# Chunk 2's first-layer products into the opening, chunk 3's first layer a step earlier

## The chip, the cores and the metric

The kernel runs on one core of one Trainium2 chip. The metric is the device time of one execution in microseconds (us); lower is better. A program on this chip has five engines with instruction queues of their own: TensorE (PE: products; PEld is its weight load), VectorE (DVE), ScalarE (ACT), GpSimd (POOL) and SyncE (SP), which here issues most DMAs.

## The reference

Two sequences of 1024 tokens with 256 features, float32, go through four layers, each with a residual. Every sequence picks its own weights by an id.

```python
x = x + L0(x)   # h = relu(x @ W1 + b1); a = h @ W2 + b2   (256 -> 64 -> 256)
                # y = x + a;  LayerNorm(y) * gamma + beta
x = x + L1(x)   # expert and shared gated FFN: (gelu(x @ Wi0) * (x @ Wi1)) @ Wo, 256 -> 1024 -> 256,
                # mixed by a softmax gate of the first token of the sequence
x = x + L2(x)   # x @ W.T + bias
x = x + L3(x)   # gelu(x @ W1 + b1) @ [W2 | We] + [b2 | be]
```

## The kernel before

The 2048 tokens are four chunks of 512 (0 and 1 are the first sequence, 2 and 3 the second). Activations lie with features on partitions, `xs[:, c]` for chunk c. Chunks 0 and 1 are written out, chunks 2 and 3 run in a loop on every engine.

The large layers split each float32 operand into a high and a low half and form a product of three passes (`product3`, L375 to L377). Layer 1 has 16 steps per chunk, 8 with the expert's weights and 8 with the shared ones. Step s has an up-group of 12 passes into one of two pairs of PSUM banks, then a down-group of 6 passes for step s - 2. Between them ScalarE takes gelu (L698), VectorE multiplies (L838), ScalarE copies the high half (L702) and VectorE forms the low half (L846). The weights come in pieces: a DMA into one of four raw slots, the high half by ScalarE (`upper_half`, L664), the low half by GpSimd (`lower_halves`, L295). A slot is loaded anew when its piece is split.

Layer 0 of a chunk is a chain over engines: `l0_hidden` (products, L389), `l0_relu_c` (ScalarE, L642), `l0_adapted` (products, L420), `l0_add` (VectorE adds the tokens, L771), `l0_tile_stats` and `l0_moments` (VectorE, L776 and L781), `l0_deviation` (ScalarE's square root, L654), `l0_normalize` (VectorE, L788), `l0_turn` (eight TensorE transposes, L434), `l0_finish` (VectorE, L796). Beta is added to x beforehand by `l0_add_beta` (ScalarE, L648). ScalarE's square root and its gelu need different tables, and a table load (`ACT_TABLE_LOAD`) stands before each change.

Chunk 0's layer 0 is the opening; it has forms of its own (`first_tokens`, `first_adapted`, `first_deviation`, L812), its beta is added by GpSimd (L341), and TensorE has dummies there (`keep_busy`, L396, products of a zeroed tile). Layer 0 of chunks 1 to 3 is woven into the 16 steps of chunk 0's layer 1 by hand-written tables, `WOVEN` on TensorE and ScalarE and `WOVEN_FIRST` and `WOVEN` on VectorE: a step's number gives what follows that step (on VectorE's first table, what stands before the step's lower half). `NF` is 8 and `S1` 16. Each engine works strictly in its written order, and semaphores join them. `first_up` (L469 to L475) is step 0's up-group; it waits for the first weight piece and for ScalarE's copy of x1 (L682).

Of the kernel before, what the change touches and what calls it, by code (L numbers as in the profile page):

```python
# [29 lines left out]
ALU = mybir.AluOpType  # L30
# [3 lines left out]
P = 128  # L34
NB, SEQ, D = 2, 1024, 256
# [59 lines left out]
def build(nc, x, x_tok, ids, l0_c, l1_e, l1_s, g0, g1,  # L95
          l2_w, l2_b, l3_w, l3_we, l3_b1, l3_bo, out):
    with ExitStack() as ctx:
# [60 lines left out]

        l0_h_ps = [ps[:, n, 0:TPB * P] for n in (0, 4, 4, 5)]
        l0_first = [ps[:, n, 0:D] for n in (2, 3, 6, 7)]  # L160
        l0_a_ps = [ps[:, n:n + KB, :] for n in (2, 6, 6, 4)]
        l0_t_ps = [ps[:, n:n + KB, :] for n in (0, 6, 4, 4)]
# [12 lines left out]
        l0_norm, l0_t, l0_x1 = (sem("l0_" + n) for n in ("norm", "t", "x1"))  # L175
        first_a, first_x, first_beta = sem("first_a"), sem("first_x"), sem("first_beta")
        hi_act = sem("hi_act")
# [19 lines left out]
        def _(sp):  # L197
# [42 lines left out]
            load_first(1)  # L240
            load_x_tok(1)
            load_first(2)
            load_l0(1, read_id(LANG + 1, l0_c.shape[0]))
            load_x(2)
            load_first(3)
            load_x_tok(2)
# [34 lines left out]
        def _(pool):  # L281
# [55 lines left out]

            pool.wait_ge(l0_h, 1)
            pool.wait_ge(first_x, 1)
            for k in range(KB):  # L340
                pool.tensor_scalar(xs[:, 0, k], xs[:, 0, k], l0c[:, 0, L0_BETA + k:L0_BETA + k + 1], None,  # L341
                                   ALU.add).then_inc(first_beta, 1)
            lower_halves(Q_E0, el, eh)
# [28 lines left out]
        def _(pe):  # L372
# [6 lines left out]
            def l0_hidden(c):  # L379
                b = c // CPB  # L380
                pe.wait_ge(x_landed[c], 16)
                pe.wait_ge(l0_landed[b], 16)
                if c == 2:
                    pe.wait_ge(l0_relu, KB * 2)
                if c == 3:
                    pe.wait_ge(l0_x1, KB * 3)
                for k in range(KB):
                    for h in range(KB):
                        mm = pe.matmul(l0_h_ps[c][h * A:(h + 1) * A], l0c[:, b, L0_W1 + k * A:L0_W1 + (k + 1) * A],  # L389
                                       xs[:, c, k, h * TPB * P:(h + 1) * TPB * P], start=(k == 0), stop=(k == KB - 1))  # L390
                mm.then_inc(l0_h, 1)

            def keep_busy(n, cols=P):

                for _ in range(n):
                    pe.matmul(ps[:, 5, 0:cols], warm[:], warm[:, 0:cols], start=True, stop=True)  # L396

# [17 lines left out]
            def l0_adapted(c, tiles=range(NT)):  # L415
                if c == 2:
                    pe.wait_ge(l0_z, KB)
                for n in tiles:
                    pe.wait_ge(l0_relu, KB * c + n // TPB + 1)
                    mm = pe.matmul(l0_a_ps[c].rearrange("p k (h d) -> p (k h) d", d=D)[:, n],  # L420
                                   h0[:, c, n * P:(n + 1) * P], l0c[0:A + 1, c // CPB, L0_W2:L0_W2 + D],
                                   start=True, stop=True)
                    if n % TPB == TPB - 1:
                        mm.then_inc(l0_a, 1)

            def l0_turn(c):
                if c == 1:
# [3 lines left out]
                for n in range(NT):  # L431
                    pe.wait_ge(l0_norm, NT * c + n + 1)
                    for k in range(KB):
                        mm = pe.transpose(l0_t_ps[c][:, k, n * P:(n + 1) * P], z[:, c, n, k * P:(k + 1) * P], ident[:])  # L434
                        if n == NT - 1:
                            mm.then_inc(l0_t, 1)
                    if c == 0:
                        keep_busy(1, A)


            WOVEN = {0: [(l0_adapted, 1, range(TPB, NT))], 1: [(l0_hidden, 2)], 3: [(l0_adapted, 2)], NF - 1: [(l0_turn, 1)],
                     NF + 2: [(l0_turn, 2)], NF + 4: [(l0_hidden, 3)], NF + 5: [(l0_adapted, 3)], S1 - 1: [(l0_turn, 3)]}


# [10 lines left out]
            keep_busy(2)  # L455
            l0_turn(0)
            l0_adapted(1, range(TPB))
            keep_busy(2)

# [42 lines left out]
            def l1_dn(i, s):  # L502
                wh, wl = (eh, el) if s < NF else (sh, sl)
                acc, j = (acc_a, s) if s < NF else (acc_b, s - NF)
                if is_chunk(i, 0) and s == 0:
                    pe.wait_ge(l0_relu, KB * 3)
                if is_chunk(i, 0) and s == NF:
# [81 lines left out]
            def layer1_second():  # L589

                for s in range(S1):
# [3 lines left out]
                    if s == GATE_STEP + 1:  # L595
                        pe.wait_ge(l1_mul, S1 + GATE_STEP)
                        gate_out(0)
                    l1_up(1, s, 0)
                    if s < LAG:
                        l1_dn(0, S1 - LAG + s)  # L600
                    else:
                        l1_dn(1, s - LAG)
# [35 lines left out]
        def _(act):  # L638
# [6 lines left out]
            def l0_add_beta(c):  # L645
                act.wait_ge(l0_h, c + 1)
                for k in range(KB):
                    last = act.activation(xs[:, c, k], xs[:, c, k], ACT.Identity,  # L648
                                          bias=l0c[:, c // CPB, L0_BETA + k:L0_BETA + k + 1])
                last.then_inc(l0_xb, 1)  # L650
# [15 lines left out]
            def x3_upper(c):  # L666
                act.wait_ge(x3_ready, c + 1)
                act.activation(x3h[:], xs[:, bass.ds(c, 1)].rearrange("p c k t -> p (c k) t"), ACT.Copy).then_inc(x3_hi, 1)

            act.dma_start(ids_s[:], ids[:]).then_inc(ids_landed, 16)  # L670
            act.dma_start(xs[:, 0], x[0]).then_inc(x_landed[0], 16)
            act.wait_ge(eps_ready, 1)
            act.activation(scrap[:], eps[:], ACT.Sqrt)
            l0_relu_c(0)
            first_deviation(0)
            first_deviation(1)
            upper_half(0)
            l0_relu_c(1, [0])
            upper_half(1)
            for k in range(KB):  # L680
# [4 lines left out]


            WOVEN = {0: [(upper_half, 3), (l0_add_beta, 1)], 1: [(l0_relu_c, 2), (upper_half, 4)],
                     2: [(upper_half, 5), (l0_add_beta, 2)], 3: [(upper_half, 6)], 4: [(upper_half, 7)],
                     5: [(upper_half, Q_S)], 6: [(l0_deviation, 1), (l0_deviation, 2), (upper_half, Q_S + 1)],
                     NF + 4: [(upper_half, Q_S + 7), (l0_relu_c, 3), (l0_add_beta, 3)], S1 - 1: [(l0_deviation, 3)]}  # L690
            WOVEN.update({s: [(upper_half, Q_S + s - 5)] for s in range(NF - 1, NF + 4)})

# [68 lines left out]
        def _(dve):  # L761
# [4 lines left out]
            def l0_add(c, k):  # L766
# [3 lines left out]
                zk = z[:, c, k * TPB:(k + 1) * TPB].rearrange("p h d -> p (h d)")  # L770
                dve.tensor_tensor(zk, l0_a_ps[c][:, k], zk, ALU.add).then_inc(l0_z, 1)  # L771

# [18 lines left out]
            def l0_finish(c):  # L791

                dve.wait_ge(*((first_beta, KB) if c == 0 else (l0_xb, c)))
                for k in range(KB):
# [20 lines left out]
            for k in range(KB):  # L815
# [6 lines left out]
                           5: [(l0_tile_stats, 2, 0)], 6: [(l0_tile_stats, 2, 1), (l0_moments, 2)],  # L822
                           NF + 5: [(l0_add, 3, 0)], NF + 6: [(l0_add, 3, 1)], S1 - 1: [(l0_tile_stats, 3, 1)]}
            WOVEN = {0: [(l0_add, 1, 1)], 2: [(l0_moments, 1)], 4: [(l0_add, 2, 1)],
                     NF - 2: [(l0_normalize, 1)], NF - 1: [(l0_normalize, 2)], NF: [(l0_finish, 1)],
                     NF + 2: [(l0_finish, 2)], NF + 6: [(l0_tile_stats, 3, 0)],
                     S1 - 1: [(l0_moments, 3), (l0_normalize, 3)]}

# [241 lines left out]
```

## Time and profile before

| | us |
|---|---|
| timed runs, median of 3 (lowest, highest) | 397.6 (397.08, 397.9) |
| the profiled execution | 396.58 |
| its span, first to last instruction | 394.8 |
| TensorE busy | 387.4 (98%) |
| VectorE, ScalarE, GpSimd busy | 201.6, 173.9, 106.5 |
| granted TensorE clock, mean | 1.00 |

The span is what the trace shows; the execution has 1.8 us around it. TensorE's busy time is nearly the span, so the views that matter are what it waits for and what it is busy with. In the timeline an instruction's length includes what it overlaps with its neighbours (a pass of 512 columns is 0.39 long, but passes follow each other every 0.23); in the chain of waits each instant is counted once. Float32 products and transposes appear as two passes each.

### The profile page before, as it was taken

The page shows a single profiled execution, that of the slowest core. Times are in us where ns is not written, and L with a number is a line of the kernel's source. Part 1 is how long each engine was busy: PE and PEld are TensorE (multiplying, and loading weights), DVE is VectorE, ACT ScalarE, POOL GpSimd, SP SyncE. Part 2 cuts the span into 40 slices and gives each one's busy share as a digit, 9 for nine tenths or more (in the row PEclk, how much of TensorE's full clock was granted, in tenths as well). Part 3 has the DMA queues.
Part 4 walks back from the last instruction along what each step waited for, and adds up shares of the span by engine and source line. Part 5 has one row for each costly group of instructions (what it writes and reads, how often), then busy time and mean ns, then how long its engine had stood idle before and what let it go on. Part 6 is the DMA issues. An engine that isn't in the chain of part 4 may idle for free.

```text
span 394.8 us, 5072 instructions
## 1 busy us (share of the span) xinstructions
PE 387.4 (98%) x1744; PEld 317.9 (81%) x1744; DVE 201.6 (51%) x320; ACT 173.9 (44%) x260; POOL 106.5 (27%) x78
## 2 busy tenths in 40 slices
PE   8999999988999999999999999999999999999996
PEld 6778888767878888888888888888888888888885
DVE  2764685264776675565533323576533332366522
ACT  2775646533245333554322333564522343465542
POOL 1744344730991699902000000500200000000000
PEclk9999999999999999999999999999999999999999
DMA  7865222100242123000100000000100000000101
GB/s 226 319 191 172 83 80 90 48 23 0 72 130 81 40 81 95 1 0 2 53 0 2 0 0 2 0 3 0 53 0 0 0 0 0 0 0 0 53 2 53
DMA packets 10453, 19.27 MB, mean 49 GB/s; under 512 B 3778, under 2 KB 5058, under 8 KB 10434
## 3 DMA queue, kind: packets, MB, share of 16 engines
q1 hardware_dynamic: 10288, 18.50, 14.6%
q10 hardware_dynamic: 146, 0.52, 0.4%
q8 instruction: 11, 0.18, 0.2%
q14 instruction: 8, 0.07, 0.1%
HBM read 16.92 MB, written 2.10 MB: 48 GB/s over the span
## 4 chain that ended last, share of the span: by engine, by line
PE 96%; DVE 2%; ACT 1%; issue 1%; DVEq 0%
PE ps L375 30%; PE ps L377 30%; PE ps L376 29%; PE ps L420 1%; PE ps L389 1%; PE ps L434 1%; PE ps L447 1%; DVE z L788 1%; PE ps L402 1%; PE ps L396 0%; PE ps L412 0%; DVE hid L838 0%; ACT L654 0%; ACT hh L702 0%; PE ps L556 0%
## 5 line engine op out<-in xcount | busy, mean ns | idle before, releaser
L838 DVE TENSOR_TENSOR hid<-ps,hid 128x512 f32<-128x512 f32 x64 | 44.2, 690 | 96.2 <-PE ps L377 84.4
L702 ACT ACTIVATE hh<-hid 128x512 fp32r<-128x512 f32 x64 | 40.4, 632 | 98.5 <-DVE hid L838 98.5
L846 DVE TENSOR_TENSOR hl<-hid,hh 128x512 fp32r<-128x512 f32 x64 | 56.2, 879 | 35.2 <-ACT hh L702 34.6
L698 ACT ACTIVATE hid<-ps 128x512 f32<-128x512 f32 x64 | 38.2, 596 | 57.8 <-PE ps L377 57.7
L938 DVE TENSOR_TENSOR hl<-hid,hh 128x512 fp32r<-128x512 f32 x32 | 23.4, 730 | 35.4 <-ACT hh L732 35.4
L375 PE MATMUL ps<-x1h,eh 128*128 128x512 f32 x96 | 37.6, 392 | 0.0
L377 PE MATMUL ps<-x1l,eh 128*128 128x512 f32 x96 | 37.4, 390 | 0.0
L376 PE MATMUL ps<-x1h,el 128*128 128x512 f32 x96 | 37.4, 389 | 0.0
L375 PE MATMUL ps<-x1h,sh 128*128 128x512 f32 x96 | 37.3, 389 | 0.0
L376 PE MATMUL ps<-x1h,sl 128*128 128x512 f32 x96 | 37.3, 389 | 0.0
L377 PE MATMUL ps<-x1l,sh 128*128 128x512 f32 x96 | 37.3, 389 | 0.0
L725 ACT ACTIVATE hid<-ps,l3b 128x512 f32<-128x512 f32 x32 | 22.1, 690 | 32.8 <-PE ps L377 32.7
L375 PE MATMUL ps<-x3h,l3h 128*128 128x512 f32 x64 | 25.2, 394 | 0.0
L375 PE MATMUL ps<-hh,l3h 128*128 128x512 f32 x64 | 25.1, 392 | 0.0
L377 PE MATMUL ps<-x3l,l3h 128*128 128x512 f32 x64 | 24.9, 389 | 0.0
L377 PE MATMUL ps<-hl,l3h 128*128 128x512 f32 x64 | 24.9, 389 | 0.0
L376 PE MATMUL ps<-x3h,l3l 128*128 128x512 f32 x64 | 24.9, 389 | 0.0
L377 PE MATMUL ps<-hl,eh 128*128 128x512 f32 x64 | 24.9, 389 | 0.0
L377 PE MATMUL ps<-hl,sh 128*128 128x512 f32 x64 | 24.9, 389 | 0.0
L375 PE MATMUL ps<-hh,eh 128*128 128x512 f32 x64 | 24.9, 389 | 0.0
L376 PE MATMUL ps<-hh,el 128*128 128x512 f32 x64 | 24.9, 389 | 0.0
L375 PE MATMUL ps<-hh,sh 128*128 128x512 f32 x64 | 24.9, 389 | 0.0
(135 smaller groups left out, 761.9 us busy)
## 6 DMA issues: line engine op xcount, KB each, us to landing
raw<-l_e SPq DMA_DIRECT2D x16, 384.0 KB, 3.1
raw<-l_s SPq DMA_DIRECT2D x8, 384.0 KB, 3.1
out<-xs SPq DMA_DIRECT2D x8, 256.0 KB, 2.1
raw<-l_w SPq DMA_DIRECT2D x8, 224.0 KB, 2.4
xs<-x SPq DMA_DIRECT2D x3, 512.0 KB, 4.9
z<-x_tok SPq DMA_DIRECT2D x3, 512.0 KB, 6.5
xs<-x ACTq DMA_DIRECT2D x1, 512.0 KB, 3.3
g0s<-g SPq DMA_DIRECT2D x1, 512.0 KB, 6.0
```

Of the source, the lines that this page charges most:

```text
L375: pe.matmul(to, wh, xh, start=start, stop=False)
L376: pe.matmul(to, wl, xh, start=False, stop=False)
L377: return pe.matmul(to, wh, xl, start=False, stop=stop)
L389: mm = pe.matmul(l0_h_ps[c][h * A:(h + 1) * A], l0c[:, b, L0_W1 + k * A:L0_W1 + (k + 1) * A], xs[:, c, k, h * TPB * P:(h + 1) * TPB * P], ...
L402: mm = pe.matmul(l0_first[n][:, k * P:(k + 1) * P], xs[:, 0, k, n * P:(n + 1) * P], ident[:], start=False, stop=False)
L420: mm = pe.matmul(l0_a_ps[c].rearrange("p k (h d) -> p (k h) d", d=D)[:, n], h0[:, c, n * P:(n + 1) * P], l0c[0:A + 1, c // CPB, L0_W2:L0_W ...
L698: act.activation(hid[:, s % 2], up[s % 2][:, 0], ACT.Gelu_apprx_tanh).then_inc(l1_gelu, 1)
L702: act.activation(hh[:, slot(i, s)], hid[:, s % 2], ACT.Copy).then_inc(l1_hi, 1)
L725: act.activation(hid[:, j % 2], up[j % 2][:, 0], ACT.Gelu, bias=l3b1[:, j:j + 1]).then_inc(l3_gelu, 1)
L838: dve.tensor_tensor(hid[:, s % 2], up[s % 2][:, 1], hid[:, s % 2], ALU.mult).then_inc(l1_mul, 1)
L846: dve.tensor_tensor(hl[:, slot(i, s)], hid[:, s % 2], hh[:, slot(i, s)].bitcast(F32), ALU.subtract).then_inc(l1_split, 1)
L938: dve.tensor_tensor(hl[:, slot(i, S1 + j)], hid[:, j % 2], hh[:, slot(i, S1 + j)].bitcast(F32), ALU.subtract).then_inc(l3_split, 1)
```

## The change

`l0_hidden(2)` goes from step 1 into the opening, behind `l0_turn(0)`. The first two of chunk 1's four `l0_adapted` products go between chunk 0's transposes, in the place of dummies; the dummies behind them go too, and two remain ahead of the transposes. `l0_hidden(3)` and `l0_adapted(3)`, with the relu, beta, additions, statistics and square root of chunk 3, move a step earlier; `l0_turn(3)` moves from the end of chunk 0 behind the up-group of step 0 of chunk 1. Chunk 0's beta goes from GpSimd to ScalarE. The PSUM banks of chunk 1's and chunk 2's layer 0 change, and with them three waits. ScalarE issues x's first chunk ahead of the ids, and SyncE loads chunk 2 of x and the second sequence's constants before the third weight piece and chunk 1's tokens.

```diff
@@ -159 @@
-        l0_h_ps = [ps[:, n, 0:TPB * P] for n in (0, 4, 4, 5)]
+        l0_h_ps = [ps[:, n, 0:TPB * P] for n in (0, 4, 6, 5)]
@@ -161 @@
-        l0_a_ps = [ps[:, n:n + KB, :] for n in (2, 6, 6, 4)]
+        l0_a_ps = [[ps[:, n], ps[:, m]] for n, m in ((2, 3), (5, 4), (6, 7), (4, 5))]
@@ -176 @@
-        first_a, first_x, first_beta = sem("first_a"), sem("first_x"), sem("first_beta")
+        first_a, first_x = sem("first_a"), sem("first_x")
@@ -241 @@
-            load_x_tok(1)
-            load_first(2)
@@ -244 @@
+            load_first(2)
+            load_x_tok(1)
@@ -338 @@
-            pool.wait_ge(l0_h, 1)
-            pool.wait_ge(first_x, 1)
-            for k in range(KB):
-                pool.tensor_scalar(xs[:, 0, k], xs[:, 0, k], l0c[:, 0, L0_BETA + k:L0_BETA + k + 1], None,
-                                   ALU.add).then_inc(first_beta, 1)
@@ -384 @@
-                    pe.wait_ge(l0_relu, KB * 2)
+                    pe.wait_ge(l0_norm, NT)
@@ -393 @@
-            def keep_busy(n, cols=P):
+            def keep_busy(n):
@@ -396 @@
-                    pe.matmul(ps[:, 5, 0:cols], warm[:], warm[:, 0:cols], start=True, stop=True)
+                    pe.matmul(ps[:, 1, 0:P], warm[:], warm[:], start=True, stop=True)
@@ -416 @@
-                if c == 2:
-                    pe.wait_ge(l0_z, KB)
@@ -419 @@
-                    pe.wait_ge(l0_relu, KB * c + n // TPB + 1)
-                    mm = pe.matmul(l0_a_ps[c].rearrange("p k (h d) -> p (k h) d", d=D)[:, n],
+                    pe.wait_ge(l0_relu, KB * c + (KB if c == 2 else n // TPB + 1))
+                    mm = pe.matmul(l0_a_ps[c][n // TPB][:, n % TPB * D:(n % TPB + 1) * D],
@@ -426 @@
-            def l0_turn(c):
+            def l0_turn(c, between=()):
@@ -437 @@
-                    if c == 0:
-                        keep_busy(1, A)
+                    if n in between:
+                        l0_adapted(1, [n])
@@ -441 @@
-            WOVEN = {0: [(l0_adapted, 1, range(TPB, NT))], 1: [(l0_hidden, 2)], 3: [(l0_adapted, 2)], NF - 1: [(l0_turn, 1)],
-                     NF + 2: [(l0_turn, 2)], NF + 4: [(l0_hidden, 3)], NF + 5: [(l0_adapted, 3)], S1 - 1: [(l0_turn, 3)]}
+            WOVEN = {0: [(l0_adapted, 1, range(TPB, NT))], 3: [(l0_adapted, 2)], NF - 1: [(l0_turn, 1)],
+                     NF + 2: [(l0_turn, 2)], NF + 3: [(l0_hidden, 3)], NF + 4: [(l0_adapted, 3)]}
@@ -456 @@
-            l0_turn(0)
-            l0_adapted(1, range(TPB))
-            keep_busy(2)
+            l0_turn(0, between=range(TPB))
+            l0_hidden(2)
@@ -506 @@
-                    pe.wait_ge(l0_relu, KB * 3)
+                    pe.wait_ge(l0_z, KB)
@@ -598 @@
+                    if s == 0:
+                        l0_turn(3)
@@ -646 @@
+                if c == 0:
+                    act.wait_ge(first_x, 1)
@@ -670 @@
-            act.dma_start(ids_s[:], ids[:]).then_inc(ids_landed, 16)
@@ -671 @@
+            act.dma_start(ids_s[:], ids[:]).then_inc(ids_landed, 16)
@@ -674 @@
+            l0_add_beta(0)
@@ -677 @@
-            upper_half(0)
@@ -678 @@
+            upper_half(0)
@@ -687 @@
-            WOVEN = {0: [(upper_half, 3), (l0_add_beta, 1)], 1: [(l0_relu_c, 2), (upper_half, 4)],
+            WOVEN = {0: [(upper_half, 3), (l0_add_beta, 1)], 1: [(upper_half, 4), (l0_relu_c, 2)],
@@ -690 @@
-                     NF + 4: [(upper_half, Q_S + 7), (l0_relu_c, 3), (l0_add_beta, 3)], S1 - 1: [(l0_deviation, 3)]}
-            WOVEN.update({s: [(upper_half, Q_S + s - 5)] for s in range(NF - 1, NF + 4)})
+                     NF + 3: [(l0_relu_c, 3), (upper_half, Q_S + 6)], NF + 4: [(upper_half, Q_S + 7), (l0_add_beta, 3)],
+                     S1 - 2: [(l0_deviation, 3)]}
+            WOVEN.update({s: [(upper_half, Q_S + s - 5)] for s in range(NF - 1, NF + 3)})
@@ -771 @@
-                dve.tensor_tensor(zk, l0_a_ps[c][:, k], zk, ALU.add).then_inc(l0_z, 1)
+                dve.tensor_tensor(zk, l0_a_ps[c][k], zk, ALU.add).then_inc(l0_z, 1)
@@ -793 @@
-                dve.wait_ge(*((first_beta, KB) if c == 0 else (l0_xb, c)))
+                dve.wait_ge(l0_xb, c + 1)
@@ -823 @@
-                           NF + 5: [(l0_add, 3, 0)], NF + 6: [(l0_add, 3, 1)], S1 - 1: [(l0_tile_stats, 3, 1)]}
+                           NF + 5: [(l0_add, 3, 0)], S1 - 2: [(l0_tile_stats, 3, 1)]}
@@ -826 @@
-                     NF + 2: [(l0_finish, 2)], NF + 6: [(l0_tile_stats, 3, 0)],
-                     S1 - 1: [(l0_moments, 3), (l0_normalize, 3)]}
+                     NF + 2: [(l0_finish, 2)], NF + 5: [(l0_add, 3, 1), (l0_tile_stats, 3, 0)],
+                     S1 - 2: [(l0_moments, 3)], S1 - 1: [(l0_normalize, 3)]}
```

Three places in the order of the instructions. The first is TensorE from chunk 0's transposes (`ident,z`) to the first product of the main loop (`x3h,eh`); `warm` marks a dummy, `l0c,h` an adapted product, `xs,l0c` a hidden one. Before (the first two rows stand four times in all, shown is the last):

```order
L434 MATMUL ps<-ident,z 128x128 x2
L396 MATMUL ps<-warm 128x64
L420 MATMUL ps<-l0c,h 128x256 x2
L396 MATMUL ps<-warm 128x128 x2
L469 MATMUL ps<-x3h,eh 128x512
```

and with the change:

```order
L427 MATMUL ps<-ident,z 128x128 x2
L413 MATMUL ps<-l0c,h 128x256
L427 MATMUL ps<-ident,z 128x128 x2
L413 MATMUL ps<-l0c,h 128x256
L427 MATMUL ps<-ident,z 128x128 x4
L384 MATMUL ps<-xs,l0c 64x256 x4
L461 MATMUL ps<-x3h,eh 128x512
```

The four dummies of 64 columns and the last two of 128 are gone, two adapted products stand between the transposes, and four hidden products of chunk 2 end the opening.

The second is ScalarE from chunk 0's relu (`h<-ps,l0c`) to its copies of x1 (`x3h<-xs`); `sd` is the square root, `eh<-raw` the high half of a weight piece. Before:

```order
L642 ACTIVATE h<-ps,l0c 64x256 x2
L659 ACTIVATE sd<-mv,eps 128x2 x2
L664 ACTIVATE eh<-raw 128x768
L642 ACTIVATE h<-ps,l0c 64x256
L664 ACTIVATE eh<-raw 128x768
L682 ACTIVATE x3h<-xs 128x512 x2
```

and with the change:

```order
L636 ACTIVATE h<-ps,l0c 64x256 x2
L644 ACTIVATE xs<-xs,l0c 128x512 x2
L655 ACTIVATE sd<-mv,eps 128x2 x2
L636 ACTIVATE h<-ps,l0c 64x256
L660 ACTIVATE eh<-raw 128x768 x2
L679 ACTIVATE x3h<-xs 128x512 x2
```

Two operations on `xs`, beta, stand between relu and square root with no table load beside them, and chunk 1's first relu stands ahead of both weight pieces.

The third is TensorE where chunk 0 ends and chunk 1 (`x1h`) begins. Before:

```order
L375 MATMUL ps<-hh,sh 128x512
L376 MATMUL ps<-hh,sl 128x512
L377 MATMUL ps<-hl,sh 128x512
L434 MATMUL ps<-ident,z 128x128 x8
L375 MATMUL ps<-x1h,eh 128x512
L376 MATMUL ps<-x1h,el 128x512
```

and with the change:

```order
L370 MATMUL ps<-x1h,eh 128x512
L371 MATMUL ps<-x1h,el 128x512
L372 MATMUL ps<-x1l,eh 128x512
L427 MATMUL ps<-ident,z 128x128 x8
L370 MATMUL ps<-hh,sh 128x512
L371 MATMUL ps<-hh,sl 128x512
```

The eight transposes of chunk 3 stood ahead of chunk 1's first up-group; they stand behind its last pass now, ahead of a down-group of chunk 0.

## Rows read from the trace of the kernel before

**Rows 1.** the page: the chain of waits that ended last, shares by engine

```profile
PE 96%; DVE 2%; ACT 1%; issue 1%; DVEq 0%
```

**Rows 2.** waits of PE: engine, line, whom it waited for; total us, times, longest

```profile
PE ps L434 <- DVE z L788: 2.6, 2, 2.4
```

**Rows 3.** timeline, end of chunk 0; columns: start us, us, engine, line, op, out<-in

```profile
82.94 0.63 ACT L702 ACTIVATE hh<-hid 128x512 fp32r<-128x512 f32 x1 [1.56 <-DVE hid L838]
...
87.16 0.39 PE L377 MATMUL ps<-hl,sh 128*128 128x512 f32 x1
87.67 1.28 ACT L654 ACT_TABLE_LOAD   x1
...
88.97 0.30 ACT L654 ACTIVATE sd<-mv,eps 128x4 f32<-128x4 f32 x1
...
89.51 1.38 DVE L788 TENSOR_SCALAR z<-z,mv,rs 128x256 f32<-128x256 f32 x4
...
89.98 1.41 PE L434 MATMUL ps<-ident,z 128*128 128x128 f32 x8 [2.43 <-DVE z L788]
...
91.14 0.48 PE L375 MATMUL ps<-x1h,eh 128*128 128x512 f32 x1
```

**Rows 4.** chain in order of time (start us, us, what): chunk 2's eight transposes between products

```profile
63.25 0.87 PE ps L434 x8
```

**Rows 5.** the same chain from chunk 0's transposes to the main loop

```profile
12.54 0.17 PE ps L396 x2
...
14.21 0.92 PE ps L420 x4
15.12 0.45 PE ps L396 x4
```

**Rows 6.** timeline of the opening, ScalarE and GpSimd

```profile
9.13 3.11 POOL L341 TENSOR_SCALAR xs<-xs,l0c 128x512 f32<-128x512 f32 x2 [7.61 <-PE ps L402]
...
10.53 0.30 ACT L659 ACTIVATE sd<-mv,eps 128x2 f32<-128x2 f32 x1 [1.66 <-DVE mv L781]
...
11.39 0.29 ACT L659 ACTIVATE sd<-mv,eps 128x2 f32<-128x2 f32 x1 [0.57 <-DVE mv L781]
...
12.45 0.47 ACT L642 ACTIVATE h<-ps,l0c 64x256 f32<-64x256 f32 x1
...
12.62 3.60 POOL L295 TENSOR_TENSOR el<-raw,eh 128x768 f32 x2 [0.38 <-ACT eh L664]
...
14.84 1.29 ACT L682 ACTIVATE x3h<-xs 128x512 fp32r<-128x512 f32 x2 [1.19 <-DVE xs L796]
```

**Rows 7.** the chain around chunk 2's hidden products

```profile
22.22 1.02 PE ps L389 x8
23.24 0.43 PE ps L375
```

**Rows 8.** timeline of steps 0 and 1, ScalarE and VectorE

```profile
21.44 1.32 ACT L648 ACTIVATE xs<-xs,l0c 128x512 f32<-128x512 f32 x2
...
23.27 0.69 DVE L838 TENSOR_TENSOR hid<-ps,hid 128x512 f32<-128x512 f32 x1 [1.15 <-ACT hid L698]
```

**Rows 9.** timeline, SyncE's issue of chunk 2 of x

```profile
7.48 0.48 SPq L229 DMA_DIRECT2D xs<-x  x1
```

**Rows 10.** DMA issues around it: KB each, us from issue to landing

```profile
xs<-x SPq DMA_DIRECT2D x1, 512.0 KB, 7.1
```

**Rows 11.** the page's DMA issues: x's first chunk, from ScalarE

```profile
xs<-x ACTq DMA_DIRECT2D x1, 512.0 KB, 3.3
```

**Rows 12.** the chain's first product groups of 256 columns

```profile
1.08 3.78 PE ps L447 x8
...
8.94 1.73 PE ps L412 x8
```

**Rows 13.** timeline, normalisation of chunk 1 beside a GpSimd piece

```profile
47.58 2.90 DVE L788 TENSOR_SCALAR z<-z,mv,rs 128x256 f32<-128x256 f32 x4
...
48.46 1.86 POOL L295 TENSOR_TENSOR sl<-raw,sh 128x768 f32 x1 [4.05 <-ACT sh L664]
```

More of the change, by code:

```diff
@@ L668, in x3_upper @@
                 act.activation(x3h[:], xs[:, bass.ds(c, 1)].rearrange("p c k t -> p (c k) t"), ACT.Copy).then_inc(x3_hi, 1)
+            act.dma_start(xs[:, 0], x[0]).then_inc(x_landed[0], 16)
             act.dma_start(ids_s[:], ids[:]).then_inc(ids_landed, 16)
-            act.dma_start(xs[:, 0], x[0]).then_inc(x_landed[0], 16)
             act.wait_ge(eps_ready, 1)
@@ L674, in _ @@
             l0_relu_c(0)
+            l0_add_beta(0)
             first_deviation(0)
             first_deviation(1)
+            l0_relu_c(1, [0])
             upper_half(0)
-            l0_relu_c(1, [0])
             upper_half(1)
```

## The prediction

> **What bounds the kernel now.** The page comes first: the chain of waits that ended last runs through TensorE for 96% of the span [rows 1]. Only what TensorE issues, or waits for, can move the end. The list of TensorE's waits comes second. Beside the wait at its start it holds one kind, transposes that wait for VectorE's normalised tiles: 2.6 us in two places, the longer 2.4 [rows 2]. Third, the timeline at that place, the end of chunk 0. TensorE's last product ends at 87.16 + 0.39 = 87.55 us; it idles 2.43; chunk 3's eight transposes take 1.41 instead of 0.87, since each pair waits for its tile; the first product of chunk 1 ends at 91.14 + 0.48 = 91.62 [rows 3, 4]. The tiles are late because their square root is the last thing ScalarE does in chunk 0, behind a table load of 1.28. Fourth, the opening, as chain and as timeline. TensorE looks busy there, but its last dummies end at 15.57 [rows 5], and ScalarE's copy of the first half of x1, without which the main loop can't start, at 14.84 + 1.29/2 = 15.49 [rows 6]. So the opening is paced by statistics and copies; dummies only fill it.
>
> The profiled execution took 396.58 us; it lies 1.0 under the median of the three timed runs, 397.6. The sum is a difference, made in the profiled execution and applied to both.
>
> **The change part by part.**
>
> *Chunk 3's transposes* stand in step 0 of chunk 1 now, behind its 12 up-products. Of the 91.62 - 87.55 = 4.07 us there remain the transposes without waits, 0.87, and one pass, 0.23. Gain **2.97 us**, if the tiles are there. TensorE reaches the first pair at 87.55 + 12 x 0.23 = 90.3 and the fourth, with 0.87/4 = 0.22 a pair, at 90.95. ScalarE's square root stands behind step 14: its copy ends at 82.94 + 0.63 = 83.57; table load, square root, table load back (1.28 + 0.30 + 1.28) end at 86.4, and only then comes step 15's gelu. That is queued ahead of the tiles: gelu and copy at 0.63 each, VectorE's product and lower half at 0.69 each, bring VectorE to 89.1; a reciprocal of some 0.2 and four normalisations, 1.38, to 90.7 [rows 3, 8]. The fourth tile has 0.25 us to spare, the first 0.6. Step 15's own product, late by the table loads, is waited for by chunk 1's second group of up-products, 4 us behind 87.55. Nothing is late, but this is the tightest place.
>
> *Chunk 3's hidden and adapted products* a step earlier are the same passes: nothing for TensorE. The hidden ones wait for chunk 2's last addition, two VectorE operations behind transposes that end at 64.12 [rows 4]; at 0.7 each that is 65.6, and TensorE has 18 products of 0.23 to do first, until 68.3.
>
> *Chunk 2's hidden products* cost 1.02 in step 1, and the next product 0.43 instead of 0.23 [rows 7]. Gain **1.22 us**, if the opening takes them for nothing. There they stand behind chunk 0's transposes and ahead of the first up-products. The transposes' last dummy, 0.17, ends at 14.21; 0.92 of adapted products and 0.45 of dummies follow now [rows 5]. 1.02 in their place ends at about 15.2, before ScalarE's 15.49.
>
> *The dummies between the transposes* took 0.17 after each of four [rows 5]. Two become adapted products of chunk 1, 0.92/2 = 0.46 each; the others go. From 12.54 on the stream is 2 x 0.46 + 3 x 0.22, until 14.12, against 14.21 - 0.17 = 14.04 now. I charge **0.1 us**; between nothing and 0.3 is possible, the latter if an adapted product waits for its relu. That relu comes right behind the second square root, at 11.39 + 0.29 = 11.7, and takes 0.47 [rows 6]; it is done at 12.2.
>
> *That relu ahead of the first upper half* delays GpSimd's first lower half by 0.47, to 12.62 + 0.47 + 3.60/2 = 14.9 [rows 6], still before 15.49, and SyncE's next load with it, which is for step 4. No cost.
>
> *Beta of chunk 0 by ScalarE*: two operations, 1.32 as for chunk 1 [rows 8]. They can start with GpSimd's, at 9.13 at the latest, and end by 10.45; the square root behind them starts at 10.53 after 1.66 idle [rows 6]. In the compiled order no table load stands there. No cost, 0.1 to spare; at worst 0.2. GpSimd loses 3.11 of work that nobody waited for, and VectorE may run freer beside it: up to 0.2 gained.
>
> *The first down-products* wait for chunk 1's two additions instead of chunk 2's relu. The second addition is queued on VectorE ahead of step 1's product at 23.27 [rows 8]; TensorE comes 12 up-products after 22.22, at 25.
>
> *The loads.* Chunk 2 of x landed 7.1 us after its issue at 7.48, at 14.6 [rows 9, 10]. Its products come at about 14.2 now. At that landing 0.4 us would be added to them: end at 15.7, loss 0.2. But 384 KB of weights and 512 KB of tokens no longer stand ahead of it. The ids, which SyncE waits for, stand behind x's first chunk, which is there 3.3 us after its issue [rows 11]; issued at 0.7, that is 4.0, about when SyncE asks. I take no cost.
>
> Sum: 2.97 + 1.22 - 0.1 = **4.1 us** less: 396.58 to 392.5 for the profiled execution, 397.6 to **393.5** for the median.
>
> A rule speaks against the change. First the row: the eight opening passes of 256 columns took 3.78, the eight at 8.94 us 1.73 [rows 12]. The second is the 2.4 GHz level, the first the low one. After 2.43 idle and eight transposes paced by tiles the next product took 0.48 [rows 3]; behind the hidden products, with no idle time before them, it is 0.43 in the chain [rows 7]. The high level had held. The Trainium skill, "TensorE: Matmul & The Clock Gate", Part 4, says that transposes don't count as busy to the gate as products do; by that, an opening without dummies could fall to the low level, and the time would be the second rival's. The trace does not bear it out so far.
>
> **The rivals.**
>
> *The transposes still wait.* For: a margin of 0.25, and four normalisations of chunk 1 took 2.90 beside a GpSimd piece instead of 1.38 [rows 3, 13]. Against: GpSimd's next work then waits for chunk 3's own x1. If it happens, the tiles come 1.5 later, TensorE waits 1.3: **394.8**. Chance 0.06.
>
> *The clock falls in the opening.* TensorE lacks work only from about 15.2 to 15.5, less than the 2.43 it bore. If it falls, the low level lasts at most as at the start, where it ended before 8.94: 6 us or so, half of it lost, 3 us: **396.5**. Chance 0.05.
>
> *ScalarE becomes the bound of the first steps,* and TensorE waits where the hidden products were. For: ScalarE has work without pause there. Against: VectorE's product of step 1 ends at 23.27 + 0.69 = 23.96 [rows 8]; TensorE needs it for step 3, 18 products behind step 2's start, 22.2 + 4.1 = 26.3. All of the 1.22 lost: **394.7**. Chance 0.05.
>
> *Slower: the loads come too late.* Chunk 2's hidden products stand ahead of the whole main loop in TensorE's queue, and everything SyncE loads behind them waits for the ids. If chunk 2 of x lands at t, the loop starts at about t + 1.1; above 14.5 each microsecond is lost whole. At 18.6 the gain is gone; at 20 the time is **399.0**. For: the ids queue behind 512 KB. Against: even in the old order it landed at 14.6. Chance 0.03.
>
> **How the numbers follow.** The forecast has 0.80; 0.01 is for what I don't see. Its own range takes in the bounds (0.3 more gained, as the 0.1 may be nothing and VectorE freer; 0.2 lost in up to three places) and the spread of the timed runs, 0.5 to either side of their median: 397.6 - 4.4 - 0.5 = 392.7 to 397.6 - 3.5 + 0.5 = 394.6. With the first and third rival and that spread it is 392.7 to 395.3; the other two, 0.08, and the edges stay out. Less than 0.2%, 0.8 us, can't be told from no change. Faster by more: the forecast, the first and third rival, and about half of the second, which stands near the border: 0.93. Same 0.04, slower 0.03.
>
> **What would show it.** Right: the wait of 2.4 for chunk 3's tiles is gone and its transposes take about 0.9 between products of chunk 1; chunk 2's hidden products start near 14.2 and end by 15.3; the main loop starts between 15.5 and 15.8; no new wait of TensorE in steps 1 to 7; ScalarE's beta ends before 10.5. Wrong: transposes that wait for VectorE in chunk 1, products of 0.43 apart after 15.6, hidden products that wait for a DMA, or a main loop that starts after 16.

## The result and the profile after

The changed kernel takes 391.62 us, median of 4 runs (391.37 to 391.75), against 397.69 for the kernel before beside it (4 runs, 397.08 to 397.9): 6.07 us less, ratio 0.985 [0.983, 0.987]. The forecast was 393.5, 392.7 to 395.3: the direction was right, the size 1.9 us too small. Its profiled execution took 391.52, span 389.7, 5.06 less than the profiled execution of before.

TensorE's waits in the changed kernel (engine, line, whom it waited for; total us, times, longest):

```profile
PE ps L440 <- DVE warm L761: 1.1, 1, 1.1
PE ps L384 <- DMA l0c<-l_c: 0.6, 1, 0.6
PE ps L461 <- ACT x3h L679: 0.6, 1, 0.6
PE ps L427 <- DVE z L786: 0.2, 1, 0.2
```

The wait of 2.4 for chunk 3's tiles [rows 2] is gone, and nothing stands in its place. Three short waits are left in the opening; the 0.2 for tiles is at chunk 1's transposes, at 48.76, where the kernel before had the shorter of its two. The timeline around the start of chunk 1 (start us, us, engine, line, operation), rows of ScalarE, VectorE and TensorE:

```profile
81.83 1.28 ACT L650 ACT_TABLE_LOAD   x1
83.13 0.30 ACT L650 ACTIVATE sd<-mv,eps 128x4 f32<-128x4 f32 x1
83.45 1.28 ACT L696 ACT_TABLE_LOAD   x1
84.74 0.60 ACT L696 ACTIVATE hid<-ps 128x512 f32<-128x512 f32 x1
...
87.58 1.38 DVE L786 TENSOR_SCALAR z<-z,mv,rs 128x256 f32<-128x256 f32 x4
...
88.12 0.39 PE L372 MATMUL ps<-x1l,eh 128*128 128x512 f32 x1
...
88.36 1.10 PE L427 MATMUL ps<-ident,z 128*128 128x128 f32 x8
...
89.21 0.48 PE L370 MATMUL ps<-hh,sh 128*128 128x512 f32 x1
```

From the start of the last pass ahead of the transposes to the start of the next are 89.21 - 88.12 = 1.09 us. Before it was 91.14 - 87.16 = 3.98 [rows 3]. The move is worth 2.89. The last tile is ready at 88.96 and is wanted at about 89.0 (88.36 and three pairs of 0.22): the margin was thinner than the 0.25 that I worked out, but it held.

The opening, same view, rows of TensorE and ScalarE:

```profile
4.40 1.05 PE L397 MATMUL ps<-ident,xs 128*128 128x128 f32 x8
...
8.35 1.34 ACT L644 ACTIVATE xs<-xs,l0c 128x512 f32<-128x512 f32 x2 [0.19 <-PE ps L397]
9.84 0.30 ACT L655 ACTIVATE sd<-mv,eps 128x2 f32<-128x2 f32 x1
...
13.31 1.08 PE L384 MATMUL ps<-xs,l0c 128*64 128x256 f32 x8
14.18 1.29 ACT L679 ACTIVATE x3h<-xs 128x512 fp32r<-128x512 f32 x2 [1.20 <-DVE xs L794]
14.95 0.47 PE L461 MATMUL ps<-x3h,eh 128*128 128x512 f32 x1 [0.56 <-ACT x3h L679]
```

Beta ends at 9.69, ahead of the square root. Chunk 2's hidden products run without a wait for x and end at 14.39; TensorE then still idles 0.56 for ScalarE's copy. So they cost nothing there. The main loop starts at 14.95, against 15.61 before. In the chain of waits chunk 2's transposes, which stood at 63.25 [rows 4], are now at

```profile
61.49 0.87 PE ps L427 x8
```

so the loop up to there takes 61.49 - 14.95 = 46.54 instead of 63.25 - 15.61 = 47.64: of the 1.22 worked out from [rows 7], 1.10 is gained.

There is one gain that I had not looked for, at chunk 1's expert gate (the softmax that mixes the expert and the shared network; it has nothing to do with the clock). The chain of waits in order of time (start us, us, what), before:

```profile
111.60 0.23 PE ps L377
111.82 0.13 issue
111.96 0.58 PE ps L556 x4
112.53 0.34 PE ps L375
```

and in the changed kernel:

```profile
106.94 0.23 PE ps L372
107.17 0.34 PE ps L548 x4
107.51 0.34 PE ps L370
```

The gate's products took 0.13 + 0.58 and take 0.34: 0.37 less. Place by place the two profiled executions differ by 2.89 + 1.10 + 0.37 + 0.66 = 5.02, of 5.06 measured. The medians differ by 1.0 more.

### The profile page after: what moved, and what is told of

Its sections match the earlier page's. It is cut to its first block, busy times and chain, and to the rows that moved or that the text cites. A ratio compares the mean times of both kernels' runs of the same rounds, so it can differ in the third digit from the quotient of the medians.

```text
span 389.7 us, 5051 instructions
## 1 busy us (share of the span) xinstructions
PE 383.8 (98%) x1732; PEld 315.9 (81%) x1732; DVE 199.9 (51%) x320; ACT 175.4 (45%) x262; POOL 103.3 (27%) x76
## 4 chain that ended last, share of the span: by engine, by line
PE 95%; DVE 1%; SPq 1%; DMA 1%; issue 1%; ACT 0%; DVEq 0%
PE ps L370 30%; PE ps L371 30%; PE ps L372 30%; PE ps L413 1%; PE ps L427 1%; PE ps L384 1%; DVE z L786 1%; SPq L235 1%; DMA l0c<-l_c 1%; PE ps L407 0%; PE ps L461 0%; PE ps L397 0%; PE ps L467 0%; PE ps L555 0%; PE ps L548 0%
## 5 line engine op out<-in xcount | busy, mean ns | idle before, releaser
L844 DVE TENSOR_TENSOR hl<-hid,hh 128x512 fp32r<-128x512 f32 x64 | 54.3, 848 | 35.9 <-ACT hh L700 35.4
L936 DVE TENSOR_TENSOR hl<-hid,hh 128x512 fp32r<-128x512 f32 x32 | 23.3, 728 | 35.5 <-ACT hh L730 35.5
L371 PE MATMUL ps<-hh,sl 128*128 128x512 f32 x64 | 24.9, 389 | 0.0
```

What stands on the lines that cost most here:

```text
L371: pe.matmul(to, wl, xh, start=False, stop=False)
L844: dve.tensor_tensor(hl[:, slot(i, s)], hid[:, s % 2], hh[:, slot(i, s)].bitcast(F32), ALU.subtract).then_inc(l1_split, 1)
L936: dve.tensor_tensor(hl[:, slot(i, S1 + j)], hid[:, j % 2], hh[:, slot(i, S1 + j)].bitcast(F32), ALU.subtract).then_inc(l3_split, 1)
```

## The experiments

Each kernel is compared with the kernel before, run beside it. The mean granted TensorE clock of every run is known as well. The edits are shown shortened.

**The kernel before once more.**

> The kernel before, once more, for its opening alone. Two theories of the 0.63 us by which the main loop of the changed kernel starts earlier (14.95 instead of 15.58 us), with TensorE's low level ending after 4.2 us instead of after 6.6. Theory A, the moment at which the clock rises differs from execution to execution and has nothing to do with the change: here the low level ends elsewhere, the start of the main loop moves by up to a microsecond with it, and the spans of the timed runs scatter. Theory B, the moment belongs to the program: the low level ends again after 6.6 us, the main loop starts at 15.6, the span is 394.8 within 0.2, and the timed runs lie where the profiled one lies. The profiled execution of before, 396.58, lay 1.1 under the median of the timed ones; theory A expects this to go on, with some executions above 397.

Measured: 397.78 (396.32 to 398.14, 12 runs), ratio 1.0007 [0.9996, 1.0019]. The runs fall into two groups. Taken together with the runs of before beside the experiments, 16 of 68 have a granted clock of 1.00 and took 396.32 to 396.86; 52 have 0.994 to 0.996 and took 397.13 to 398.14. The profiled execution behind the prediction, 396.58, was one of the few. The profiled one here is one of the many, 397.81. Its timeline at the end of chunk 0, TensorE:

```profile
89.63 1.41 PE L434 MATMUL ps<-ident,z 128*128 128x128 f32 x8 [2.43 <-DVE z L788]
90.79 0.48 PE L375 MATMUL ps<-x1h,eh 128*128 128x512 f32 x1
91.11 0.47 PE L376 MATMUL ps<-x1h,el 128*128 128x512 f32 x1
91.38 0.63 PE L377 MATMUL ps<-x1l,eh 128*128 128x512 f32 x1
91.81 0.63 PE L375 MATMUL ps<-x1h,eh 128*128 128x512 f32 x1
...
94.36 0.55 PE L375 MATMUL ps<-x1h,eh 128*128 128x512 f32 x1
94.75 0.39 PE L376 MATMUL ps<-x1h,el 128*128 128x512 f32 x1
```

and by windows (stretch, length, busy time of five engines, granted clock, DMA share, GB/s):

```profile
88.00:90.00 2.00, 0.37 (x3) 0.25 (x3) 1.33 (x9) 1.97 (x3) 0.00 (x0) 1.00 0.00 0
90.00:92.00 2.00, 2.00 (x11) 1.54 (x11) 0.55 (x2) 0.22 (x1) 0.00 (x0) 0.82 0.00 0
92.00:94.00 2.00, 2.00 (x7) 1.52 (x6) 0.00 (x0) 0.60 (x1) 0.00 (x0) 0.50 0.00 0
94.00:96.00 2.00, 2.00 (x9) 1.65 (x8) 0.52 (x1) 0.00 (x0) 0.00 (x0) 0.82 0.00 0
```

The wait is the same 2.43, but half a microsecond into the products behind the transposes, at about 91.3, the clock falls to 0.50, the 1.2 GHz level. Passes are 0.43 apart instead of 0.23. The passes from 91.11 to 94.75 took 3.64 for nine steps of 0.23, 2.07: 1.6 us lost. TensorE is busy all that time, so no list of waits shows it; the row of the clock does. The medians of the two groups, 396.67 and 397.73, are only 1.1 apart: the profiled execution without the fall started its main loop 0.4 later (15.61) than this one (15.20), and whether that holds for the groups is not known.

**Chunk 3 back.** All of chunk 3's edits undone in the changed kernel (shown are TensorE's):

```diff
-            NF + 3: [(l0_hidden, 3)], NF + 4: [(l0_adapted, 3)]}
+            NF + 4: [(l0_hidden, 3)], NF + 5: [(l0_adapted, 3)], S1 - 1: [(l0_turn, 3)]}
...
-                    if s == 0:
-                        l0_turn(3)
```

> The changed kernel with chunk 3's layer 0 back in its old steps on all engines and its transposes back at the end of chunk 0. The theory of the sum: 2.97 us come back, 391.6 + 3.0 = 394.6 us, and TensorE's wait of 2.4 before the transposes is there again. A rival, the wait went for another reason (the earlier loop start, or GpSimd): under 1 us comes back, 392.0 to 392.6. The gate's wait of 0.3 at TensorE in chunk 1, gone in the changed kernel, should be back as well if it came from the late x1 of chunk 3; then 394.9.

Measured: 395.75 (394.82 to 396.69, 6 runs), ratio 0.995 [0.993, 0.997]. Three runs at clock 1.00 took 394.82 to 394.98, three at 0.994 to 0.996 took 396.51 to 396.69. Without the fall chunk 3's part is worth 394.95 - 391.62 = 3.33, the wait and the expert gate; with it 1.6 more.

**Dummies in the wait.** The kernel before with TensorE kept at work while it waits:

```diff
-            S1 - 1: [(l0_turn, 3)]}
+            S1 - 1: [(fill, 11), (l0_turn, 3)]}
+            def fill(n):
+                pe.wait_ge(l0_z, KB * 3)
+                keep_busy(n)
```

> The kernel before with eleven dummy products of 128 columns put into TensorE's wait at the end of chunk 0, ahead of chunk 3's transposes; nothing that is computed changes, and the normalised tiles come when they came. Theory G (most timed runs of before hold a fall of the granted clock after the idle 2.4 us and the paced transposes): the wait becomes busy time, the same length to 0.2 us, the clock stays at its high level and every run lies at 396.3 to 396.9; ratio to before 0.997. Rival (the clock falls by chance, or for the transposes alone, whatever lies ahead of them): the runs stay spread, most at 397.1 to 398.1, ratio 1.000. Rival (the dummies only delay the transposes): 398 or more.

Measured: 396.28 (396.07 to 396.88, 10 runs), ratio 0.9972 [0.9962, 0.9981], the granted clock 0.999 or 1.00 in all ten. The timeline, TensorE:

```profile
87.07 0.39 PE L377 MATMUL ps<-hl,sh 128*128 128x512 f32 x1
87.30 2.62 PE L396 MATMUL ps<-warm 128*128 128x128 f32 x22
89.88 1.41 PE L434 MATMUL ps<-ident,z 128*128 128x128 f32 x8
91.04 0.48 PE L375 MATMUL ps<-x1h,eh 128*128 128x512 f32 x1
```

The tiles come no sooner, 3.97 us lie between the same two passes as before, and the kernel is still 1.33 us faster. So some 1.3 us of the median of before hang on TensorE standing idle there, beyond the wait itself; the clock, which now holds in all ten runs, is what differs. Not all is explained by it: the runs lie 0.4 below those runs of before that had no fall either (median 396.67).

**Products between the late transposes.** Does the idle wait alone bring the fall, or do the paced transposes belong to it?

```diff
+                    if c == 3 and n < NT - 1:
+                        pe.matmul(ps[:, 5, (n + 1) * P:(n + 1) * P + A], warm[:], warm[:, 0:A], start=True, stop=True)
```

> The kernel before with a dummy product of 64 columns behind each of the first three pairs of chunk 3's transposes; the wait of 2.43 ahead of them stays as it is. Theory T (the stretch behind which the clock falls is the wait and the paced transposes together, transposes not counting as products do): the products break it, the clock falls in fewer of the runs than before's 42 of 53, or in none, and the median goes to 396.4 to 397.0. Rival I (the idle wait alone brings the fall): the runs are spread as before's, most at 397.2 to 398.2, median 397.6 to 398.0.

Measured: 396.88 (396.63 to 398.23, 11 runs), ratio 0.9989 [0.9976, 1.0002]. The clock fell in 3 of 11 runs, in 10 of 15 of before beside them: rarer, as far as so few runs can say, and not gone. In the profiled execution, one of the three, it fell earlier, while TensorE still stood idle:

```profile
89.55 0.69 PE L434 MATMUL ps<-ident,z 128*128 128x128 f32 x2 [2.43 <-DVE z L790]
```

```profile
88.00:90.00 2.00, 0.45 (x2) 0.45 (x3) 1.33 (x8) 1.97 (x3) 0.00 (x0) 0.85 0.00 0
90.00:92.00 2.00, 2.00 (x13) 2.00 (x12) 0.47 (x2) 0.14 (x1) 0.00 (x0) 0.50 0.00 0
```

A mean of 0.85 over two microseconds is 0.6 of them at the low level, so it fell at about 89.4, ahead of the first transpose at 89.55. In that run the idle wait was enough by itself; the transposes were not needed. Whether elsewhere they belong to it is open: the added products also fill the gaps that transposes leave when each pair waits for its tile.

**One edit in the kernel before.** The transposes moved, nothing else:

```diff
-            S1 - 1: [(l0_turn, 3)]}
+            }
...
+                    if s == 0:
+                        l0_turn(3)
```

> The kernel before with one edit alone: chunk 3's transposes stand behind the up-products of step 0 of chunk 1; their chain stays at its old steps. Theory G (the median of before holds the wait of 2.97 and, in most runs, a fall of the clock behind it; the move takes both, and 0.34 at the gate of chunk 1): runs of before without a fall lie at 396.3 to 396.9, less 3.31, plus 0.2 for tiles that come a little late: 392.9 to 393.6, with the clock high in all runs, 4.0 to 4.7 below the median of before. Rival (the move gives its wait and nothing else; the rest of the change's 6 us lies in the opening): 394.3 to 394.9.

Measured: 393.28 (392.98 to 393.56, 5 runs), ratio 0.990 [0.988, 0.992], clock 0.998 to 1.00. This edit takes 4.35 of the change's 6.07 us. In its profiled execution 1.27 us lie between the passes around the transposes, 2.71 less than before, and the expert gate takes 0.37, 0.34 less; the 1.3 that remain are as much as the dummies in the wait returned.

**Place or chain.** The changed kernel with chunk 3's chain at its old steps and its transposes where the change puts them:

> The changed kernel with chunk 3's hidden and adapted products, relu, beta, additions, statistics and square root back at the steps of before, but its transposes left behind the up-products of step 0 of chunk 1. Theory P (the place of the transposes gives the gain; the earlier chain only gives room): the first up-products of chunk 1 cover the wait, the last tiles come 0 to 0.6 late, no clock fall: 391.6 to 392.3. Rival (the chain a step earlier is what gives the gain): 393 or more, with a wait of 1 us or more for VectorE's tiles in chunk 1.

Measured: 392.09 (391.89 to 392.25, 4 runs), ratio 0.986 [0.985, 0.988], clock 1.00. And the other way about, the chain early and the transposes at the end of chunk 0:

> The changed kernel with chunk 3's chain a step earlier as it is, but its transposes back at the end of chunk 0. Theory P: with the chain early the first tile still comes 2 us or more after chunk 0's last product (step 15's gelu stands behind two table loads), so 2.5 to 3.3 us come back, 394.1 to 394.9 with the high clock, and 1.6 more in runs where the clock falls. Rival (the earlier chain alone is enough): within 1 us of the changed kernel, 391.6 to 392.6.

Measured: 394.7 (394.38 to 396.34, 6 runs), ratio 0.994 [0.992, 0.996]; two of the six at clock 0.996 took 396.06 and 396.34. Its timeline:

```profile
88.19 1.41 PE L427 MATMUL ps<-ident,z 128*128 128x128 f32 x8 [2.25 <-DVE z L784]
```

The earlier chain alone shortens the wait by 0.18: step 15's gelu starts at 84.89, behind table loads at 81.98 and 83.60, and VectorE, which finishes step 15 first, normalises from 87.72. The place gives the gain; the chain adds up to 0.5 (0.17 of it around the transposes, 1.26 against 1.09). One edit at a time the medians go 397.63, 393.28 (transposes moved), 392.09 (the rest without the chain) and 391.62.

**Chunk 2's hidden products back in step 1,** with nothing in their place (and chunk 2's relu ahead of the weight piece again):

```diff
             l0_turn(0, between=range(TPB))
-            l0_hidden(2)
...
+            1: [(l0_hidden, 2)],
```

> The changed kernel with chunk 2's hidden products back in step 1 (relu of chunk 2 ahead of the weight piece again) and nothing in their place in the opening, so that TensorE stands idle for some 1.5 us before the main loop. The theory of the sum: 1.22 us come back, 391.6 + 1.2 = 392.8. The rival of the clock: the idle time lets it fall, passes behind 15 us are 0.43 apart for a while and the time is 393.5 to 395.8. If ScalarE had set the pace of the first steps, nothing comes back: 391.6.

Measured: 393.17 (392.65 to 393.48, 4 runs), ratio 0.989 [0.988, 0.991], clock 1.00 in all: 1.55 more, at an expected 1.2. In its profiled execution TensorE idles 1.57 ahead of the main loop and the clock holds.

**The loads in their old order:**

```diff
+            load_x_tok(1)
+            load_first(2)
             load_l0(1, read_id(LANG + 1, l0_c.shape[0]))
             load_x(2)
-            load_first(2)
-            load_x_tok(1)
```

> The changed kernel with SyncE's loads in the order of before: chunk 1's tokens and the third weight piece ahead of the second sequence's constants and chunk 2 of x. Theory L (the new order of the loads is what lets chunk 2's hidden products stand in the opening): chunk 2 of x lands near 14.6 instead of some 12, the hidden products wait 0.5 to 1.5 us for it, the main loop starts that much later: 392.1 to 393.1. Rival (the order buys nothing, chunk 2 would be there anyway): 391.6, within 0.3.

Measured: 392.76 (392.45 to 394.95, 5 runs), ratio 0.989 [0.987, 0.991]. Timeline and windows of the profiled execution, 394.95:

```profile
13.12 0.60 PE L427 MATMUL ps<-ident,z 128*128 128x128 f32 x4
15.88 1.41 PE L384 MATMUL ps<-xs,l0c 128*64 128x256 f32 x8 [2.15 <-DMA xs<-x]
17.21 0.80 PE L461 MATMUL ps<-x3h,eh 128*128 128x512 f32 x1
```

```profile
14.00:16.00 2.00, 0.12 (x2) 0.13 (x4) 1.96 (x3) 1.43 (x3) 2.00 (x2) 1.00 0.99 382
16.00:18.00 2.00, 2.00 (x10) 1.05 (x11) 2.00 (x3) 1.96 (x3) 1.07 (x2) 0.62 0.75 227
18.00:20.00 2.00, 2.00 (x7) 1.53 (x6) 0.18 (x1) 0.47 (x1) 1.27 (x1) 0.52 0.56 189
```

The order is worth 1.1 us. In two of five runs, 394.36 and 394.95, the clock fell; in the profiled one it did so behind a wait of 2.15 us. Here two rivals of the prediction are seen at once, the late load and the clock that falls in the opening; what kept them away is the new order.

**The ids ahead of x's first chunk,** as before:

> The changed kernel with the ids issued before x's first chunk again, all else as changed. If x's earlier landing is what made the opening 0.63 us shorter: first tokens at 4.65 instead of 4.40, main loop at about 15.2 to 15.6, time 0.3 to 0.6 above 391.6. If the order only costs (SyncE's reads of the ids took 2.3 instead of 1.3 us beside x's transfer, and the constants landed at 5.94, for which the hidden products of chunk 0 waited 0.63): the constants land at about 5.0 to 5.3, and the time is 0 to 0.5 below 391.6. If it is the chance of the clock, the low level ends elsewhere and the time differs by that alone.

Measured: 391.89 (391.75 to 392.05, 4 runs), ratio 0.986 [0.984, 0.987]: 0.27 more. In its profiled execution the first tokens start at 4.67 and the main loop at 15.24. The kernel with the early chain and the late transposes, which issues x first, has 4.67 and 15.11, so 0.27 is within what the opening varies by itself, and the three readings are not told apart.

**No dummies at all** (the last `keep_busy(2)` out):

> The changed kernel without the four passes of dummies that are left ahead of chunk 0's transposes. Theory S (the opening is paced by statistics and copies; dummies only fill idle time, and the idle time is far shorter than the 2.4 us behind which the clock fell): 391.4 to 391.9, the clock high. Rival (they hold the clock up): the clock falls in the opening in some runs, those at 393 or more.

Measured: 391.44 (391.39 to 391.79, 4 runs), ratio 0.985 [0.983, 0.987], clock 1.00. No difference to the changed kernel.

**One adapted product behind the transposes:**

```diff
-            l0_turn(0, between=range(TPB))
+            l0_turn(0, between=[0])
+            l0_adapted(1, [1])
```

> The changed kernel with the second of chunk 1's adapted products behind chunk 0's transposes instead of between them. Theory S: the last two tiles are normalised at 12.84, the transposes that are held up by the product in the changed kernel end 0.2 to 0.3 earlier, and so do the finish, the copy and the main loop; the hidden products still end before the copy: 391.3 to 391.5, 0.1 to 0.3 below the changed kernel. Rival (the start of the main loop hangs on something else): 391.6, no difference.

Measured: 391.75 (391.5 to 392.04, 4 runs), ratio 0.986 [0.984, 0.988]. The expectation missed. Its normalisations end at 13.34 and the finish starts at 13.85, 0.51 later; in the changed kernel it is 12.84 and 13.39, 0.55. The last tile paces the transposes, the product between them does not. No version beat the changed kernel by more than its runs spread.

**The opening, side by side.** Profiled executions show what its 0.66 is. TensorE's token products and the main loop's first pass, before:

```profile
4.67 2.05 PE L402 MATMUL ps<-ident,xs 128*128 128x128 f32 x8
...
15.61 0.47 PE L469 MATMUL ps<-x3h,eh 128*128 128x512 f32 x1
```

before with one edit, whose opening is the same code:

```profile
4.77 1.13 PE L402 MATMUL ps<-ident,xs 128*128 128x128 f32 x8 [0.31 <-DMA xs<-x]
...
15.00 0.47 PE L469 MATMUL ps<-x3h,eh 128*128 128x512 f32 x1
```

and the changed kernel with chunk 3's chain late:

```profile
4.68 1.91 PE L397 MATMUL ps<-ident,xs 128*128 128x128 f32 x8
...
15.40 0.47 PE L461 MATMUL ps<-x3h,eh 128*128 128x512 f32 x1 [0.56 <-ACT x3h L679]
```

Either code has executions in which the eight token products take about 2 us and others in which they take about 1. Like with like, the change's opening is 0.2 (15.61 and 15.40) and 0.05 (15.00 and 14.95) earlier. Over all profiles of either opening the main loop starts at 15.00, 15.12, 15.20, 15.48 and 15.61 with the opening of before and at 14.95, 15.05, 15.11 and 15.40 with that of the change: 0.15 earlier in the mean, less than either spread. So most of the 0.66 is chance. That it is the moment at which the clock rose is read from the lengths of the passes alone; the clock column is 1.00 over the whole opening in all these profiles.

## Why the prediction was off

The forecast was 4.1 us less. The profiled executions differ by 5.06, the medians by 6.07, so it missed in two places, by 1.0 in each: in the sum for the profiled execution, and in carrying that sum to the median. The medians add up to 2.9 (transposes) + 1.1 (hidden products) + 0.37 (expert gate) + 0 to 0.2 (opening) + 1.3 (clock) = 5.7 to 5.9. The last 0.2 to 0.4 is not placed; the opening varies by as much. The forecast had the first two terms.

**The step that failed: "The sum is a difference, made in the profiled execution and applied to both."** The profiled execution lay 1.0 under the median and 0.5 under the lowest of three timed runs. I noted that and asked nothing of it. It was an execution of the rarer kind, without the fall of the clock that 52 of 68 runs have behind the very wait that the change removes. So the median had some 1.3 more to lose than the profile showed. That the medians differ by only 1.0 more than the profiles is because the profiles' 5.06 has about 0.5 of luck in the opening, which the medians lack.

**In the sum itself** two terms were wrong. The expert gate, 0.37, was put at nothing without being looked at. The opening was to lose 0.1 and to start the main loop between 15.5 and 15.8; it started at 14.95, 0.66 earlier than before, and of that the runs give the change 0.2 at most. The sign was missed.

**The sentence behind it, "The high level had held", failed with it.** It was right of one execution, and I took it as a property of the kernel. I looked for a fall in the opening only. There it did not come in the changed kernel, with dummies or without; TensorE idles 0.56 there, and even 1.57 was borne. The Trainium skill, "TensorE: Matmul & The Clock Gate", Part 4, which says that transposes don't count as busy to the gate as products do, I read as a warning against the opening and set aside. The runs at the end of chunk 0 don't settle it: with products between the transposes the clock fell in 3 of 11 runs instead of 10 of 15, but in one of the three it fell ahead of the first transpose.

**Chunk 3's transposes, 2.97:** held, 2.89 between the same passes, and 3.33 with the expert gate. The gate's 0.37 goes with the place of the transposes: it takes 0.34 to 0.40 in the profiles of all eight kernels that have them in step 0, and 0.12 or 0.13 ahead of it and 0.58 in those that have them at the end of chunk 0, filled or not. The reason, that TensorE's later work then comes that much behind the other engines, so that the gate's inputs are there, is argued.

**Chunk 2's hidden products, 1.22:** held, 1.10 at the place. Undone, they cost 1.55 in the medians; the opening's own spread, 0.2 to 0.4 between runs, is of the size of the rest.

**Dummies, beta, relu:** nothing to be seen, as taken. The reason given for the dummies, that they only fill, is borne out by the kernel without any. Beta and relu were not tried by themselves.

**The loads, no cost:** held, but my bound was wrong. I took chunk 2 of x to land at 14.6 in the old order and to cost 0.4; in that order it held TensorE until 15.88. The row of before [rows 10] was read as if nothing else in the opening had moved; with x's first chunk ahead of the ids, SyncE's issues come later, that of chunk 2 of x at 8.36 instead of 7.48 in this order.

**The rivals** did not come about. Two of them did in the kernel with the old order of the loads.

## What to carry over

A profile is one execution. Where it lies outside the timed runs, find out what they have that it lacks before applying its difference to their median; here the mean granted clock of each run told it at once. A single profile of each kernel doesn't settle a few tenths in the opening either, as the start of the main loop moved by 0.6 between executions of the same code. A wait of TensorE is dearer than its length when the clock falls with it, and where the wait itself can't be moved, dummy products in it return that part, 1.33 of 397.61 us here. Take the waiting instruction to a place where its engine has other work, before advancing the chain that it waits for: the place alone gave 4.35 us, 1.3 of it the clock's, the earlier chain up to 0.5.

## What the runs showed of the hardware

The kernel before idles 2.43 us and then runs 1.41 of paced transposes, in both of its profiles. The clock fell in 52 of its 68 executions and held in 16, by the mean granted clock of each. The medians of the two groups are 1.1 us apart (396.67 and 397.73); in the profiled one with the fall it cost 1.6. With dummy products in the wait it fell in none of 10. In a profiled run with products between the transposes it fell 0.15 ahead of the first of them, with TensorE idle for 2.3 us; in the profiled run of before it came half a microsecond into the products behind the transposes. A wait of 2.15 for a DMA was followed by a fall too, in a kernel in which two of five runs have one; 1.57 in the profile of a kernel with four runs was not, and none of the four has one. What decides between the executions of one program was not tried.
